# Loads in the order of use, engine orders from an adjusted plan, and masked copies on GpSimd, in a decoder layer on 8 cores

## The chip, the cores and the metric

One Trainium2 chip, all 8 cores. Each core computes one half (128 of 256 positions) of one of the four sequences, so cores 0 and 1 share a sequence, and so on. The cores do not exchange anything. The metric is the device time in microseconds of the slowest core; lower is better. The engines of a core are TensorE (PE), VectorE (DVE), ScalarE (ACT), GpSimd (POOL) and SyncE (SP), which only issues transfers here.

## The reference, cut to what matters

```python
# x: (4, 256, 256), ctx: (4, 256, 128); all float32
def attn(x):                                  # 16 heads of 16
    q, k, v = l2n(x @ Wq) / 4, l2n(x @ Wk), silu(x @ Wv)
    beta = sigmoid(x @ Wb)                    # (L, 16), one number per head
    for t in range(256):                      # delta rule, S: 16 x 16 per head
        delta = (v[t] - S.T @ k[t]) * beta[t]
        S = S + outer(k[t], delta)
        o[t] = S.T @ q[t]
    return (o * rsqrt(mean(o * o) + eps) * o_norm_weight) @ Wo
def ssm(ctx, z):                              # 256 channels, 16 states
    u = silu(causal_conv4(in_proj @ ctx) + conv_b)
    dt_lo, B, C = split(x_proj @ u)
    delta = softplus(dt_proj @ dt_lo + dt_b)
    state = state * exp(delta * A) + (delta * u) * B      # over the positions
    return (sum(state * C) + D * u) * silu(z)
def ffn(u):                                   # 2 shared and 16 routed experts of 176
    gates = normalised sigmoid scores of the best 4 of 16
    return u + sum(shared) + sum(gate_e * (relu(u @ w1_e + b1_e) @ w2_e + b2_e))
x = layernorm(x + attn(x))
x = layernorm(x + ssm(ctx, x))
x = layernorm(x + ffn(x))
```

## The kernel before, in words

**The delta rule** is computed in 16 chunks of 16 positions. For each chunk and head, products of K, K and Q (called P0 to P3, four chunks each) give the 16 x 16 triangular matrices. VectorE inverts all of them at once (solve0: seven steps of a product and a reduction, L1070 to L1077; solve1: two block products, L1083 to L1089; solve2: the scaling with beta and a transpose, L1096 and L1097). UW0 to UW3 on TensorE give U and W for four chunks each. VectorE makes from each W two copies masked by head (`tile_w`, L1147). GQ0 to GQ3 give what has to be taken off the transition and read-out matrices, and VectorE's top0 to top3 (L1158) put both into `steps`. The tile `steps` must hold, before that, masked copies of K and of the masked product M (`times`, L890: four activations of ScalarE, 128 x 1024 each). The recurrence then goes over the chunks: S0 to S14 on TensorE (L609), each followed by a copy mv1 to mv15 on ScalarE (L906). O0 to O3 are the outputs, then come the head norm (osq, osum, ors, on), the product with Wo (L709; Wo is scaled once by `wos`, L895) and the first layer norm (ln0, ln1, lnorm).

**The state-space part** runs beside it: convolution on VectorE, `u` on ScalarE, `rows` (B, C and the low-rank dt) on TensorE, which go to memory and come back spread over all partitions (`bc_b`, `bc_c`, 3 MB). Softplus is ScalarE's L839 to L845 and GpSimd's L504 to L506; GpSimd also makes `du` (L508) and the state inputs dbu 0 to 3 (L444); VectorE makes dbu 4 to 7. Each of eight rounds has a decay (ScalarE, L856), a scan (VectorE, L1044), a product with C (add, VectorE, L1050) and a sum over the states (TensorE, L582).

**The tail** is strictly in order: y, second norm, scores and gates, nine blocks of hidden units of 352 columns (hid on TensorE, L745; gated on VectorE, L1236 to L1244), seven groups of transposes (turn, L756, copied by ScalarE, L961), seven groups of output products (out, L767), the last norm.

**What sets the order.** A planner written in the kernel (class `Plan`, L95) holds for each step its engine, its cost in us and what it waits for. It plays the work through and takes, again and again, the step that can begin first; steps of the state-space part stand behind all others at a tie (`AHEAD`). For TensorE it also models that instructions come in blocks of 128 matmuls, 3.75 us apart at least. The result is one fixed list for each engine, in which the step is written out. `FILL` puts dummy matmuls of 512 columns ahead of eight steps (8 ahead of P0, 38 ahead of UW0, 9 ahead of wo1, 26 ahead of yT). The lists after the solve before the change, and after it:

```
VectorE before: vt UW0 UW1 scan0 top0 top1 UW2 scan1 UW3 scan2 top2 top3 add0 scan3 add1
  dbu4 scan4 osum0 dbu5 scan5 on0 add2 add3 ln0 dbu6 scan6 osum1 dbu7 on1 add4 scan7 ln1 add5 add6 lnorm z add7
VectorE after:  vt scan0 top0 add0 scan1 add1 top1 scan2 scan3 add2 add3 top2 dbu4 top3 dbu5
  scan4 scan5 osum0 dbu6 scan6 add4 on0 add5 osum1 dbu7 on1 ln0 add6 ln1 scan7 add7 lnorm z
```

**The transfers before**: SyncE issues xk (x transposed and Wk, 512 KB), const (178 KB), qvb (Wq, Wv and Wb with each column of Wb repeated 16 times, 768 KB), router, late, w1; ScalarE's queue issues ctx (256 KB), xproj, dtproj.

Of the kernel before, what the change touches and what calls it, by code (L numbers as in the profile page):

```python
# [90 lines left out]
def stage(name):  # L91

    return "ssm" if name in SSM else "else"


class Plan:


    def __init__(self):
        self.ops, self.turns, self.ins = {}, {}, {}  # L100
        self.order = {e: [] for e in ("pe", "act", "dve", "pool", "sp")}
# [70 lines left out]
def attention(op, eye, conv):  # L172

    k = op("pe", "k", 0, 1.9, takes=["k"], ins=8)
    k = op("act", "k", 0, .6, [k])
# [1206 lines left out]
```

## Time and profile before

| | |
|---|---|
| median of 3 runs | 141.72 us (141.26 to 142.17) |
| the profiled execution's own time | 141.84 us |
| its span, slowest core (core 6) | 139.5 us |
| spans of the eight cores | 137.4 to 139.5 us |
| TensorE matmul busy | 109.0 us (78%), 27.1 of it dummy matmuls |
| VectorE busy | 84.0 us (60%) |
| ScalarE busy | 50.5 us (36%) |
| GpSimd busy | 19.8 us (14%) |

The page's first part gives how long each engine was busy. That TensorE is busy most says little here, because a quarter of it is dummy work. What counts is the chain of waits, which follows from the last instruction back to what released it, and the view in order of time. In these views a bracket at the end of a row tells how long the engine was idle before it and what ended that; "issue" is idle time in which the engine waited for nothing that the profile shows. L and a number is a line of the kernel. The 2.3 us between the span and the device time lie around the kernel.

### The profile page before, as it was taken

Reading aid. Unit: us, or ns where it says so; the run is one execution under the profiler, and the core shown is the slowest. Engines: PE = TensorE matmul, PEld = TensorE weight load, DVE = VectorE, ACT = ScalarE, POOL = GpSimd, SP = SyncE. Lnnn points to the kernel's source line nnn. Section 1 sums busy time; section 2 is a strip of 40 time slices with the busy share of each in tenths; the row PEclk is TensorE's granted clock in tenths of the full one; section 3 lists DMA queues with packets and bytes.
Section 4 is the critical chain, followed back from the end, with each engine's and each line's share of the span. In section 5 each row is a group of like instructions: output and inputs, shape, how many; then the busy total and the mean of one; then the engine's idle time right before and its main releaser. Section 6 shows DMA issues by size and latency. Waiting matters only on the chain. (4 is left out here: it accounts for less than half of the span.)

```text
span 139.5 us, 3726 instructions; the slowest of 8 cores (137.4 to 139.5 us)
## 1 busy us (share of the span) xinstructions
PE 109.0 (78%) x1593; PEld 72.1 (52%) x1596; DVE 84.0 (60%) x162; ACT 50.5 (36%) x106; POOL 19.8 (14%) x19
## 2 busy tenths in 40 slices
PE   6489991999925925498996897529999998999950
PEld 2076561744404615366665763427444567788730
DVE  0035634389993596987999679984521877253021
ACT  3001896499935813065257503204001013011400
POOL 0000000000079999100000000030002000000001
PEclk9977999999996595555555559995999999999998
DMA  2999993000849860000000698998100000000001
GB/s 53 243 277 306 309 350 127 5 16 9 145 131 252 262 111 5 5 0 5 5 5 5 120 211 195 265 289 276 60 0 0 5 2 0 0 0 0 0 0 38
DMA packets 8650, 14.24 MB, mean 102 GB/s; under 512 B 641, under 2 KB 6331, under 8 KB 8507
## 3 DMA queue, kind: packets, MB, share of 16 engines
q1 hardware_dynamic: 8203, 13.64, 36.3%
q10 hardware_dynamic: 432, 0.38, 0.9%
q8 instruction: 12, 0.20, 0.6%
q14 instruction: 3, 0.02, 0.1%
HBM read 13.86 MB, written 0.16 MB: 101 GB/s over the span
## 5 line engine op out<-in xcount | busy, mean ns | idle before, releaser
L592 PE MATMUL bank<-zeros 128*128 128x512 bf16 x110 | 27.1, 400 | 1.4 <-DVE zeros L1248 1.2
L1044 DVE TENSOR_TENSOR_SCAN hst_all<-decay,hst_all 128x1024 f32<-128x1024 f32 x8 | 20.4, 2544 | 1.3 <-POOL hst_all L444 1.2
L592 PEld LDWEIGHTS bank<-zeros 128*128 128x128 bf16 x113 | 11.2, 101 | 14.6 <-issue 2.3
L856 ACT ACTIVATE decay<-delta,neg_a 128x255 f32<-128x255 f32 x32 | 13.6, 495 | 6.2 <-DVE hst_all L1044 4.7
L582 PE MATMUL bank<-hst_all,const 128*128 128x256 f32 x32 | 13.4, 576 | 2.8 <-DVE hst_all L1050 2.8
L745 PE MATMUL bank<-w,x3T 128*128 128x352 f32 x36 | 11.8, 464 | 0.0
L609 PE MATMUL bank<-mv,steps 64*32 64x16 f32 x496 | 9.7, 212 | 2.6 <-ACT mv L906 2.1
L514 POOL TENSOR_SCALAR ln_r<-ln_mv 128x1 f32<-128x1 f32 (+1 forms) x3 | 0.7, 222 | 77.4 <-DVEq L1007 41.3
L767 PE MATMUL bank<-w,hst_all 128*128 128x256 f32 (+1 forms) x50 | 11.6, 381 | 0.1
L582 PEld LDWEIGHTS bank<-hst_all,const 128*128 128x128 f32 x32 | 8.7, 290 | 5.3 <-DVE hst_all L1050 3.6
L444 POOL TENSOR_TENSOR hst_all<-du,bc_b 128x1024 f32<-128x1024 f32 x4 | 11.3, 2853 | 0.1
L609 PEld LDWEIGHTS bank<-mv,steps 64*32 64x32 f32 x496 | 8.1, 146 | 5.9 <-issue 2.9
L767 PEld LDWEIGHTS bank<-w,hst_all 128*128 128x128 f32 (+1 forms) x50 | 9.4, 190 | 2.1 <-ACT hst_all L961 0.4
L626 PE MATMUL bank<-early 128*128 128x256 f32 x32 | 8.6, 416 | 2.2 <-DMA early<-in_xk 2.2
L906 ACT ACTIVATE mv<-bank 128x64 f32<-128x64 f32 x16 | 3.5, 219 | 16.0 <-PE bank L609 12.5
L961 ACT ACTIVATE hst_all<-bank 128x512 f32<-128x512 f32 (+1 forms) x7 | 3.9, 551 | 14.5 <-PE bank L756 14.3
L626 PEld LDWEIGHTS bank<-early 128*128 128x128 f32 x32 | 6.2, 200 | 5.1 <-DMA early<-in_xk 3.1
L598 PE MATMUL bank<-vkp,tile_w 32*32 32x32 f32 x256 | 4.8, 237 | 4.4 <-issue 4.4
L1236 DVE TENSOR_TENSOR bc_b<-bank,early 128x352 f32<-128x352 f32 x9 | 4.7, 523 | 5.6 <-PE bank L745 5.0
L1158 DVE SCALAR_TENSOR_TENSOR steps<-bank,const,steps 128x256 f32<-128x256 f32 x16 | 6.6, 475 | 2.4 <-PE bank L598 2.4
L598 PEld LDWEIGHTS bank<-vkp,tile_w 32*32 32x32 f32 x256 | 4.1, 149 | 7.2 <-issue 7.2
L745 PEld LDWEIGHTS bank<-w,x3T 128*128 128x128 f32 x36 | 6.4, 190 | 2.6
(136 smaller groups left out, 140.7 us busy)
## 6 DMA issues: line engine op xcount, KB each, us to landing
w<-in_w SPq DMA_DIRECT2D x3, 1056.0 KB, 16.5
bc_b<-scr_x SPq DMA_DIRECT2D x4, 512.0 KB, 10.6
w<-in_w SPq DMA_DIRECT2D x1, 1664.0 KB, 18.4
early<-in_b SPq DMA_DIRECT2D x1, 1584.0 KB, 11.9
w<-in_w SPq DMA_DIRECT2D x1, 1536.0 KB, 22.2
bc_c<-scr_x SPq DMA_DIRECT2D x4, 256.0 KB, 11.7
early<-in_qvb SPq DMA_DIRECT2D x1, 768.0 KB, 10.0
late<-in_late SPq DMA_DIRECT2D x1, 528.0 KB, 10.9
```

What stands on the lines that cost most here:

```text
L444: return engine.tensor_tensor(h, du[:, :, :].unsqueeze(1).broadcast_to([P, NS, 2, L]), bc_b[:, NS * i:NS * i + NS, :].unsqueeze(2).broadca ...
L582: mm = pe.matmul(o[:, 0:2 * OWN].rearrange("p (e t) -> p e t", e=2), ident, hst[i % NH][:, n, :, L - OWN:L], start=(i == 0 and n == 0), st ...
L592: pe.matmul(bank[IDLE_BANK][:, 0:IDLE_N], zeros[:, 0:P], zeros[:, :], start=True, stop=True)
L598: mm = pe.matmul(o[to:to + TP, at], stationary[r].rearrange("p g n -> p (g n)"), moving[r], start=start, stop=True, skip_group_check=True)
L609: mm = pe.matmul(out_at(half, odd, slice(to, to + TP)), steps[r, odd, place(half, c), kind, :, :].rearrange("p g n -> p (g n)"), mv[r, 2 * ...
L626: mm = pe.matmul(to, w, xT[:, kt, :], start=(kt == 0), stop=(kt == KT - 1))
L745: mm = pe.matmul(o[:, 0:FB], x3T[:, kt, :], w1[:, kt, FB * j:FB * j + FB], start=(kt == 0), stop=(kt == KT - 1))
L767: pe.matmul(o[:, 0:D], hT[r, f, :], w2[r, f, :], start=(f == 0), stop=False)
L856: act.activation(decay[i % 2][:, n, e, 1:L], delta[:, e, 1:L], ACT.Exp, scale=neg_a[:, e, NS * i + n:NS * i + n + 1]).then_inc(s_decay, 1)
L1044: dve.tensor_tensor_scan(h, flat(decay[i % 2][:, :, :, :]), h, 0.0, ALU.mult, ALU.add).then_inc(s_scan, 1)
L1158: note(dve.scalar_tensor_tensor(out=to, in0=o, scalar=state_mask[:, HT * odd + g:HT * odd + g + 1], in1=to, op0=ALU.mult, op1=ALU.add))
L1236: link(dve.tensor_tensor(h, take(key)[:, 0:FB], b1[:, FB * j:FB * j + FB], ALU.add))
```

## The change

- **Transfers.** All early loads go on SyncE's queue, in this order: xk, wq (256 KB), const without the identity, ctx, wvb (Wv and the 16 columns of Wb), xproj, dtproj, the identity, router, late, w1. GpSimd spreads Wb's columns 16-fold (`wb`), and b waits for that. ScalarE issues no transfer.
- **Placement.** `times` and `wos` go from ScalarE to GpSimd. The masked copies of W go from VectorE to ScalarE (two activations of 128 x 128 for each group instead of one product of 128 x 256). The decays wait for delta only, not for du.
- **Order.** The costs in the plan are new, the loads are in it, `AHEAD` is replaced by a table of offsets (`LATER`) for 36 steps. `FILL` stays. From that table and the costs follow: TensorE `k q ssk ssq xe b P0 P1 P2 P3 rows v dt UW0 UW1 GQ0 GQ1 S0 UW2 UW3 S1 S2 S3 GQ2 GQ3 S4 sum0 ...`, where it was `k xe q ssk ssq b P0 P1 P2 v P3 rows dt UW0 UW1 GQ0 GQ1 UW2 S0 UW3 S1 ...`; GpSimd `wb times wos dt du dbu0 dbu1 dbu2 dbu3 ln yT fin`; in the FFN `hid0 to hid4 turn0 hid5 to hid8 turn1 to turn6 out0 to out6`, where turns and outputs stood between the blocks.

```diff
-            k = min(open_, key=lambda k: (ways[k][0], -way[k] - AHEAD[stage(k[1])]))
+            k = min(open_, key=lambda k: (ways[k][0] + LATER.get(k, 0.0), -way[k]))
...
-    times = op("act", "times", 0, 4.2, [a])
-    wos = op("act", "wos", 0, .7, [times])
+    times = op("pool", "times", 0, 6.0, [a])
+    wos = op("pool", "wos", 0, 1.0, [times])
...
             sp.dma_start(xk[:, :, :], xk_d.rearrange("(k p) n -> p k n", p=P)).then_inc(s_xk, 16)
-            sp.dma_start(const[:, :], const_d).then_inc(s_const, 16)
-            sp.dma_start(qvb[:, :, :], qvb_d.rearrange("(k p) n -> p k n", p=P)).then_inc(s_qvb, 16)
+            sp.dma_start(wq[:, :, :], wq_d.rearrange("(k p) n -> p k n", p=P)).then_inc(s_wq, 16)
+            sp.dma_start(const[:, 0:C_ALL - P], const_d[:, 0:C_ALL - P]).then_inc(s_const, 16)
+            sp.dma_start(cx[:, :], ctx_d).then_inc(s_ctx, 16)
+            sp.dma_start(wvb[:, :, :], wvb_d.rearrange("(k p) n -> p k n", p=P)).then_inc(s_wvb, 16)
...
@@ gpsimd
+            def times():
+
+                pool.wait_ge(s_kc, NQ)
+                pool.wait_ge(s_at, NQ)
+                for odd in range(2):
+                    for g in range(HT):
+                        m = time_mask[:, HT * odd + g:HT * odd + g + 1]
+                        pool.tensor_scalar(steps[:, odd, :, :, g, :], vkp[:, :, C:W3].rearrange("p m (k n) -> p m k n", k=2), m, None,
+                                           ALU.mult).then_inc(s_times, 1)
+                        pool.wait_ge(s_times, HT * odd + g + 1)
...
+            pool.wait_ge(s_wvb, 16)
+            pool.tensor_copy(wb.rearrange("p k (h n) -> p k h n", n=DH),
+                             wvb[:, :, D:D + H].unsqueeze(3).broadcast_to([P, KT, H, DH])).then_inc(s_wb, 1)
...
@@ scalar
+                if name[:2] == "UW":
+                    q = int(name[2])
+                    o = mn(take(f"R{q}")[:, 4 * CQ * DH:6 * CQ * DH])
+                    for g in range(HT):
+                        act.activation(tile_w[:, 2 * CQ * q:2 * CQ * q + 2 * CQ, g, :], o, ACT.Copy,
+                                       scale=head_minus[:, g:g + 1]).then_inc(s_tile_w, 1)
...
-            act.dma_start(cx[:, :], ctx_d).then_inc(s_ctx, 16)
-            act.dma_start(xproj[:, :, :], xproj_d.rearrange("(e p) k -> p e k", p=P)).then_inc(s_xproj, 16)
-            act.dma_start(dtproj[RTD:RTD + DR, :], dtproj_d).then_inc(s_dtproj, 16)
```

## Rows read from the trace of the kernel before

**Rows 1.** The chain that ended last: start us, us, what.
```profile
93.11 4.58 PE bank L582 x12
...
103.31 0.23 PE bank L716 x2
...
133.83 0.64 PE bank L772 x2
```

**Rows 2.** Timeline of TensorE's matmuls: start, us, what, [idle before, releaser].
```profile
1.18 4.01 PE L592 MATMUL bank<-zeros 128*128 128x512 bf16 x9 [1.18 <-DVE zeros L1248]
...
7.38 2.76 PE L626 MATMUL bank<-early 128*128 128x256 f32 x8 [2.19 <-DMA early<-in_xk]
...
19.09 2.01 PE L598 MATMUL bank<-ekq,tile_k 32*32 32x48 f32 x169
...
23.91 0.46 PE L598 MATMUL bank<-ekq,tile_k 32*32 32x48 f32 x23 [2.81 <-issue]
24.29 1.99 PE L626 MATMUL bank<-early 128*128 128x256 f32 x8
26.22 0.88 PE L598 MATMUL bank<-ekq,tile_k 32*32 32x48 f32 x64
...
53.70 0.58 PE L598 MATMUL bank<-vkp,tile_w 32*32 32x32 f32 x26 [4.11 <-issue]
```

**Rows 3.** Stretches: busy by engine, then granted clock, DMA share, GB/s.
```profile
7.00:10.00 3.00, 2.62 (x9) 2.16 (x10) 1.05 (x9) 0.00 (x0) 0.00 (x0) 0.74 0.96 271
...
95.00:97.20 2.20, 2.20 (x6) 1.50 (x6) 0.92 (x2) 1.70 (x2) 0.00 (x0) 0.50 0.76 250
97.20:98.00 0.80, 0.80 (x5) 0.42 (x5) 0.26 (x1) 0.00 (x0) 0.00 (x0) 0.99 0.54 186
```

**Rows 4.** Tile tt in the solve: durations ns min/median/max, first and last start.
```profile
L1076 DVE TENSOR_TENSOR two<-a_own,tt x7: 166/263/495, 28.8 to 32.1; 128x4 f32<-128x4 f32 x1, 128x16 f32<-128x16 f32 x1, 128x36 f32<-128x36 f32 x1, 128x64 f32<-128x64 f32 x1
L1077 DVE TENSOR_REDUCE tt<-two x7: 161/222/358, 29.0 to 32.6; 128x4 f32<-128x4 f32 x1, 128x8 f32<-128x16 f32 x1, 128x12 f32<-128x36 f32 x1, 128x16 f32<-128x64 f32 x1
L1083 DVE TENSOR_TENSOR two<-a_own,tt x2: 1030/1034/1037, 33.0 to 33.9; 128x512 f32<-128x512 f32 x2
...
L1097 DVE STREAM_TRANSPOSE at_g<-tt x1: 1080/1080/1080, 41.0 to 41.0; 128x512 f32<-128x512 f32 x1
```

**Rows 5.** Timeline of VectorE and GpSimd, 27 to 67 us.
```profile
27.69 1.09 DVE L1070 STREAM_TRANSPOSE a_own<-at_g 128x512 f32<-128x512 f32 x1
...
39.19 1.27 POOL L504 TENSOR_TENSOR sp_w<-sp_w,sp_z 128x512 f32<-128x512 f32 x1 [38.37 <-ACT sp_w L845]
...
47.38 4.35 DVE L1044 TENSOR_TENSOR_SCAN hst_all<-decay,hst_all 128x1024 f32<-128x1024 f32 x1 [1.21 <-POOL hst_all L444]
...
54.41 1.66 DVE L1158 SCALAR_TENSOR_TENSOR steps<-bank,const,steps 128x256 f32<-128x256 f32 x4 [1.13 <-PE bank L598]
...
56.65 2.28 DVE L1044 TENSOR_TENSOR_SCAN hst_all<-decay,hst_all 128x1024 f32<-128x1024 f32 x1
...
66.38 0.69 DVE L1050 TENSOR_TENSOR hst_all<-hst_all,bc_c 128x512 f32<-128x512 f32 x1 [0.32 <-DVE steps L1158]
```

**Rows 6.** GpSimd's L444 touching 47 to 50 us, then touching 50 to 53.7.
```profile
L444 POOL TENSOR_TENSOR hst_all<-du,bc_b x3: 2352/2358/4349, 44.9 to 49.5; 128x1024 f32<-128x1024 f32 x3
...
L444 POOL TENSOR_TENSOR hst_all<-du,bc_b x1: 4349/4349/4349, 49.5 to 49.5; 128x1024 f32<-128x1024 f32 x1
```

**Rows 7.** Timeline of ScalarE: the masked copies.
```profile
30.26 4.27 ACT L890 ACTIVATE steps<-vkp,const 128x1024 f32<-128x1024 f32 x4
```

**Rows 8.** Timeline of VectorE in the FFN.
```profile
115.52 0.52 DVE L1236 TENSOR_TENSOR bc_b<-bank,early 128x352 f32<-128x352 f32 x1
...
116.87 0.53 DVE L1236 TENSOR_TENSOR bc_b<-bank,early 128x352 f32<-128x352 f32 x1
```

**Rows 9.** Groups by line and shape: count, busy us, mean ns, idle before.
```profile
L767 PE MATMUL bank<-w,hst_all 128*128 128x256 f32 x48 | 11.1, 381 | 0.1
...
L1147 DVE TENSOR_TENSOR tile_w<-bank,const 128x256 f32<-128x256 f32 x4 | 1.7, 418 | 2.9 <-PE bank L663 2.6 <-DVE steps L1158 0.2
```

More of the change, by code:

```diff
@@ L77 @@
 BLOCK, FETCH = 128, 3.75
-SSM = ("decay", "dbu", "scan", "add", "sum", "bc")
-AHEAD = {"ssm": 0.0, "else": 20.0}
+W_ENGINE = "act"
+LOADS = dict(xk=5.4, wq=.9, const=.5, ctx=.9, wvb=1.0, rest=1.0, late=2.5)
 POOL_DBU = range(0, 4)
+LATER = {
+    ("act", "UW3", 0): -8, ("act", "decay", 0): 2.5, ("act", "decay", 1): 4, ("act", "decay", 6): 0.6,
+    ("act", "decay", 7): 4, ("act", "mv11", 0): 1.5, ("act", "mv13", 0): 1.5, ("act", "mv2", 0): -1, ("act", "mv3", 0): -2.5,
+    ("act", "ors0", 0): 1.5, ("dve", "add", 1): -0.3, ("dve", "conv", 0): 0.6, ("dve", "osum1", 0): -8,
+    ("dve", "scan", 4): 0.6, ("dve", "scan", 6): -4, ("dve", "top0", 0): -2.5, ("dve", "top2", 0): 1, ("pe", "GQ0", 0): -4,
[4 rows of a table added]
+}
 IDLE_BANK, IDLE_N = 7, 512
 FILL = {("k", 0): 9, ("P0", 0): 8, ("dt", 0): 8, ("UW0", 0): 38, ("wo1", 0): 9, ("yT", 0): 26, ("x3T", 0): 12, ("score", 0): 3}
-def stage(name):
-    return "ssm" if name in SSM else "else"
 class Plan:
@@ L213, in attention @@
         if c < NC - 1:
-            step.append(op("pe", f"S{c}", 0, .35, [copy[c], top[q], tw[(c + 1) // CQ]], ins=16))
+            step.append(op("pe", f"S{c}", 0, .4, [copy[c], top[q], tw[(c + 1) // CQ]], ins=16))
     done = []
@@ L246, in work @@
-    dt = op("pe", "dt", 0, 1.0, [dtlo], takes=["dt"], ins=2)
-    dt = op("act", "dt", 0, 4.0, [dt], frees=["dt"])
-    du = op("pool", "dt", 0, 5.0, [dt])
-    zero = op("dve", "zero", 0, .2)
+    loads, last = {}, None
+    for name, us in LOADS.items():
+        last = loads[name] = op("load", name, 0, us, [last])
+    wb = op("pool", "wb", 0, 1.0, [loads["wvb"]])
+    xe = op("pe", "xe", 0, 1.9, [loads["ctx"]], takes=["xe"], ins=4)
+    eye = op("dve", "eye", 0, .4, [loads["const"]])
+    conv = op("dve", "conv", 0, 3.7, [xe], frees=["xe"])
@@ L255, in work @@
-        scan[i] = op("dve", "scan", i, 2.35, [decay, dbu[i]])
-        add[i] = op("dve", "add", i, .65, [scan[i]])
-        sums[i] = op("pe", "sum", i, 1.0, [add[i], sums.get(i - 1)], takes=["ysum"] * (i == 0), ins=4)
+        dbu[i] = op("pool" if on_pool else "dve", "dbu", i, 2.85 if on_pool else 1.25, [du, bcs[NS * i // BCS], sums.get(i - NH), dbu.get(i - 1)])
+        scan[i] = op("dve", "scan", i, 2.35, [decay, dbu[i], scan.get(i - 1)])
+        add[i] = op("dve", "add", i, .65, [scan[i], add.get(i - 1)])
@@ L258, in work @@
+        sums[i] = op("pe", "sum", i, 1.9, [add[i], sums.get(i - 1)], takes=["ysum"] * (i == 0), ins=4)
+    silu = op("act", "silu", 0, 1.3, [decay, norms])
     y_out = op("dve", "y_out", 0, .6, [sums[NIT - 1]], frees=["ysum"])
     d = op("dve", "z", 0, .9, [lnorm])
-    a = op("act", "z", 0, .5, [d])
+    a = op("act", "z", 0, .5, [d, silu])
     d = op("dve", "gate", 0, .4, [a, y_out])
@@ L1358 @@
     shared = {k: np.ascontiguousarray(a) for k, a in shared.items()}
-    names = ("xk", "ctx", "const", "qvb", "xproj", "dtproj", "late", "router", "b1", "b2", "w1", "w2")
+    names = ("xk", "ctx", "const", "wq", "wvb", "xproj", "dtproj", "late", "router", "b1", "b2", "w1", "w2")
     in_maps = []
```

176 lines of the change are left out of this document (94 added, 82 removed), and 4 rows, old and new, of the table LATER.

## The prediction

> **What bounds the kernel now.** I read the chain that ended last, then the engines in order of time, then single tiles. The chain names what sets the end: the last state sums run from 93.11 to 97.70 us, dummy matmuls fill TensorE until 103.3, and from there to the end (FFN, last norm) TensorE is busy almost without a gap [rows 1]. So the change can win only ahead of the last sum, and every microsecond there counts once. Three stretches lie ahead of it. Until P0 at 19.09 TensorE works back to back from the landing of xk at 7.38 [rows 2]. Then P0 to P3, held 2.81 us by "issue" ahead of 23.91, with v (1.99 us) between P2 and P3 [rows 2]. From 27.69 VectorE alone sets the pace with the triangular solve, to 42.12 [rows 4, 5]. After it the scans, the recurrence and the copies share VectorE, TensorE and ScalarE.
>
> **1. Loads in order of use.** xk landed at 7.38 [rows 2], beside ctx (0.26 MB) on the other queue. Now everything waits behind xk on SP's queue, and wq (256 KB) stands where 768 KB stood. TensorE's first seven operations are the same ones in another order (k, q, ssk, ssq, xe, b, 8 fills), 11.71 us without a gap, so P0 moves only with k. At the 0.27 MB/us that all loads together got from 7 to 10 us [rows 3], ctx's share costs about 1.0 us; with part of const gone from beside it too I take -1.1 (bounds: -0.3, if xk is held by its own latency, to -1.8). The copy that spreads wb on GpSimd has some 4 us before b wants it: nothing; if that cover goes, b is late by the rest. The split ident part is wanted only after 40 us: nothing.
>
> **2. v and the rows behind P3.** The planner's lists, worked out from the costs and offsets in the diff, give TensorE "P0 P1 P2 P3 rows v dt". The stall comes after the same number of instructions, so P3 ends at 26.22+0.88-1.99 less 1.1, 24.0. On VectorE bt (1.02 us) now stands between P2 and P3, after the stall that used to hide it, and eats half. The solve begins at 25.5 instead of 27.69: -2.2 in all with step 1.
>
> **3. times and wos on GpSimd.** ScalarE loses 4.27 us of masked copies [rows 7], and its softplus begins at about 30 instead of 34.5. What GpSimd needs for a 128x1024 masked copy no row shows. Nearest are its two-input product of that size, 2.35 us, and ScalarE's copy, 1.07 [rows 6, 7]; one input instead of two speaks for the lower half, I take 1.6 each, 0.9 for wos. What matters is what this does to VectorE. GpSimd's second product ran its 2.35 us to 49.6; the scan issued at 47.38 lasted 4.35 instead of 2.28, that is, it stood until that product was over; the third product, begun at 49.5, lasted 4.35 too and ended 2.1 us after the scan [rows 5, 6]. They took turns. The masked accumulations with one input in PSUM at 54.41 took 1.66 for four of 256 elements beside the fourth product: not held [rows 5, 6].
> The copies begin at 26.0, when the last kc is there, which is when the solve begins. The solve is seven products of two SBUF inputs with a reduce behind each [rows 4]; each product that meets a running copy waits for it, and covers only its reduce and the gap (0.25). Four copies and wos: 1.0 + 3 x 1.35 + 0.6 = +5.7 us (bounds: 0, if one-input copies don't take turns, to +8.6 at 2.35 each).
> The Trainium skill (SBUF — State Buffer, section "Who interferes with whom") says that a VectorE instruction with two SBUF inputs contends with a GpSimd instruction that reads SBUF, and that the later one blocks fully; by it the copies do hold the products, as the rows show for two-input work. GPSIMD Engine Reference, section 3.1, gives 769 ns for 512 elements of one input; by an estimate from that a copy is 1.5 us and the term +5.3.
>
> **4. softplus, du and dbu on GpSimd inside the solve.** ScalarE's part of dt is ready at 34.7 instead of 39.1, and GpSimd's three steps, du and dbu 0 and 1 (1.27 each, then 2.35 [rows 5, 6]) fall on the four large products of the solve (1.03 each [rows 4]) instead of after it. With each engine taking its turn: solve0 ends 36.5; if VectorE keeps the turn for two products queued without a wait, the products end at 39.7 and 44.0, the last product (with beta) waits for dbu 0 until 46.3, and the solve's transpose ends at 48.0; if GpSimd gets in between every two, at 52.4. Without any turn-taking it would be 39.9. I take 48.0: 5.9 later than the 42.12 of before, where GpSimd began at 39.19.
>
> **5. Behind the solve.** Before, scan 0 lost 2.07 to GpSimd, and TensorE stood 4.11 us before 53.70 with "issue" while the broadcasts of bc_b and bc_c were landing or had just landed [rows 2, 5]. Both go: dbu 0 and 1 are done, and the broadcasts (2.8 us earlier) have landed by 48. tile_t to 49.35, decay 0 to 51.05, the rest of dbu 2 holds scan 0 to 53.65, top0 55.3, add 0 behind dbu 3 56.5, scan 1 to 58.8. In the profile scan 1 ends at 58.93 [rows 5]. So steps 1 to 5 come to -0.1; the late solve eats all that the order won.
> W on ScalarE takes two activations of about 0.28 for one VectorE product of 0.42 [rows 9], ahead of a chain in which VectorE is the later; the two behind this point save it 0.8 us. One top group (1.66) is still open, one add (0.69) is done: +1.0. The nine fills ahead of wo1 now stand behind sum 4 and hold ln1: +0.3. So 38.8 us (58.93 to 97.70) become 39.3: +0.5 (bounds: -3.5, if the about 4 us in which VectorE idles here close up, to +2.5).
>
> **6. The fills ahead of yT.** Behind the last add TensorE has one sum and 26 fills. Before, 12 matmuls ran from 93.11, the granted clock was 0.50 until 97.2 and 0.99 from there [rows 1, 3], and the fills took 0.23 us each. Now sums 5 and 6 run early; TensorE idles through ln1, scan 7 and add 7 (some 4 us), and the clock is at its low level (1.2 GHz) when the fills begin. At that level a fill takes 0.445 us [rows 2]. If 6 of 26 run so: +1.2 (bounds 0 to +5.5). Its cover (x_own, y_out) is shorter than the fills.
>
> **7. FFN.** All nine hidden blocks now come first, then turns 1 to 6, then all outputs. VectorE makes a block every 1.35 us [rows 8]: the ninth is done at 123.5. TensorE has 4 blocks and 3 turns to do after turn 0 and is at turn 4 at 121.0; it waits for blocks 8 and 9 and begins the outputs at 124.05; 48 matmuls in 11.1 [rows 9] and b2 0.65 end at 135.75, against 134.47 [rows 1]: +1.3 (0 to +2).
>
> **Sum:** -0.1 + 0.5 + 1.2 + 1.3 = +2.9 on the profiled execution's 141.84, 144.7; the median of the runs is 0.1 lower, so 144.6.
>
> **Rivals.** (a) GpSimd's one-input copies don't hold VectorE. Then solve0 ends at 30.8, softplus meets the last products only, the solve ends at 41 to 42, scan 0 stands about where dbu 1 lets it, and the last sum comes at 94: -3.7 + 1.2 + 1.3 = -1.2, 140.5. For it: the rows show turns only with two GpSimd inputs. Against: a GpSimd that reads SBUF at all is what the two cases share. Chance 0.2. (b) The other side, faster: no contention worth counting, because the copies take about 1.1 us and the solve's small products slip between them. It is decided at solve0: if its seven products lose under 1.5 us in all, the order's gain of 5 us at the last sum stands: -5.2 + 2.5, 139.0. Against it are the 2.07 us lost by scan 0. Chance 0.15. (c) GpSimd gets in between every two products: solve at 52.4, +3.3 on my sum, 148. Nothing in the rows speaks for either arbitration. Chance 0.2. (d) The order does nothing: TensorE's "issue" stalls, 4.11 and 2.81 us in [rows 2], set the pace, and early starts only lengthen them. Then only the start's 1 us, less the tail: 142. Chance 0.05. My forecast has 0.4.
>
> **Range and chances.** The likeliest case's own range is 143 to 146.5; (a), (b) and (c) reach from 139 to 148. I leave out a tenth at each side: 138.9 to 147.8. A measurement of this kernel tells 1% (1.4 us) from no change. Slower than 143.1: the forecast but for a sixth of it, and (c), 0.53. Faster than 140.3: (b) and half of (a), 0.25. Within 1%: the rest, 0.22.
>
> **What would show it.** Step 1: L626 begins at 6.3. Step 3: L1076 group means well above 0.26 (1 us for the first four), the masked copies on GpSimd 1.6 each or more. Step 4: L1097 ends near 48. Step 5: no long "issue" row in GQ1, scan 1 ends near 59. Step 6: fills behind the last sum longer than 0.23. Step 7: TensorE idle ahead of the last two groups of turns. The forecast is wrong if L1076 is unchanged; then (a) or (b) holds.

## The result, and the profile after

The changed kernel takes 149.82 us (median, 149.54 to 151.0) where the kernel before takes 141.94 (141.26 to 147.11) on the same chip: ratio 1.0541, interval 1.0456 to 1.0626. It is slower, as forecast, but by 7.9 us and not by 2.9, and lies outside the range (138.9 to 147.8).

In some executions two or more cores show a mean granted clock under 0.79 and the time is longer (4 of the 46 executions of the kernel before whose clocks are on record); such slow executions are mostly left out of the ratios, but the changed kernel has 2 to 6 such cores in every one of its six, so that its ratio holds them.

The first view is the span and mean granted clock of each core.

```profile
core 0: 140.7 us, clock 0.851
core 1: 143.6 us, clock 0.844
core 2: 147.5 us, clock 0.734
...
core 5: 147.9 us, clock 0.734
```

Cores 0 and 1 never showed the level of 0.81 that is told of below, and took 140.7 and 143.6 us where the same cores took 138.3 and 137.5 before; the slowest core took some 4 us more than core 1. Stretches of core 2 after (busy by engine, granted clock, DMA share, GB/s) show where the clock falls:

```profile
8.00:9.00 1.00, 1.00 (x7) 0.87 (x6) 0.08 (x1) 0.17 (x1) 0.00 (x0) 1.00 0.81 201
9.00:10.00 1.00, 1.00 (x4) 0.32 (x2) 0.00 (x0) 0.60 (x1) 0.09 (x1) 0.91 0.89 262
10.00:12.00 2.00, 2.00 (x6) 1.23 (x6) 0.04 (x1) 1.55 (x3) 0.52 (x1) 0.81 0.96 290
...
115.00:135.00 20.00, 20.00 (x80) 14.88 (x79) 9.86 (x31) 4.12 (x8) 0.00 (x0) 0.81 0.00 1
```

It is 1.00 until about 9 us, 0.81 from 10 us, and 0.81 still in the FFN. The Trainium skill (TensorE: Matmul & The Clock Gate, Part 1) tells of a peak-current limit that takes a die to 13/16 of the full clock when three of its cores run dense matmuls; the level agrees, but here cores 0 and 1 of the same die never went to it.

The rest of the loss is easiest read on core 1, which never showed 0.81. TensorE on core 1 after (start, us, what, [idle before, releaser]):

```profile
7.02 5.17 PE L680 MATMUL bank<-early 128*128 128x256 f32 x16 [1.82 <-DMA early<-in_xk]
...
18.32 2.01 PE L648 MATMUL bank<-ekq,tile_k 32*32 32x48 f32 x169
23.59 1.97 PE L648 MATMUL bank<-ekq,tile_k 32*32 32x48 f32 x87 [3.26 <-issue]
...
48.54 1.19 PE L728 MATMUL bank<-ekq,const 128*128 128x256 f32 x2 [4.43 <-issue]
...
56.17 0.41 PE L659 MATMUL bank<-mv,steps 64*32 64x16 f32 x16 [3.27 <-issue]
...
89.61 3.25 PE L642 MATMUL bank<-zeros 128*128 128x512 bf16 x9
92.70 1.03 PE L765 MATMUL bank<-late,sq_q 128*128 128x256 f32 x4
93.56 1.89 PE L632 MATMUL bank<-hst_all,const 128*128 128x256 f32 x8
98.34 1.72 PE L632 MATMUL bank<-hst_all,const 128*128 128x256 f32 x4 [2.88 <-DVE hst_all L1098]
99.84 6.92 PE L642 MATMUL bank<-zeros 128*128 128x512 bf16 x26
...
125.39 0.55 PE L812 MATMUL bank<-const,bc_b 128*128 128x128 f32 x3 [0.57 <-DVEq L1289]
126.75 0.55 PE L812 MATMUL bank<-const,bc_b 128*128 128x128 f32 x3 [0.81 <-DVEq L1289]
127.14 10.96 PE L823 MATMUL bank<-w,hst_all 128*128 128x256 f32 x50
```

k and q run in a row (x16). P0 is 0.8 us earlier than in [rows 2], which show core 6, yet P2 resumes at 23.59, hardly before the 23.91 there. The "issue" waits behind the solve are still there, 4.43 and 3.27 us. Nine dummy matmuls stand ahead of wo1 (L765), the last sum waits 2.88 us for VectorE, the 26 dummy matmuls take 6.92, and TensorE waits twice ahead of turns. GpSimd on core 1 after:

```profile
26.76 13.71 POOL L536 TENSOR_SCALAR steps<-vkp,const 128x1024 f32<-128x1024 f32 x4 [16.18 <-ACT vkp L940]
40.56 1.56 POOL L543 TENSOR_SCALAR late<-late,const 128x512 f32<-128x512 f32 x1
42.20 1.27 POOL L524 TENSOR_TENSOR sp_w<-sp_w,sp_z 128x512 f32<-128x512 f32 x1
```

And VectorE on core 1 after:

```profile
27.43 0.46 DVE L1124 TENSOR_TENSOR two<-a_own,tt 128x4 f32<-128x4 f32 x1
...
30.20 0.82 DVE L1124 TENSOR_TENSOR two<-a_own,tt 128x144 f32<-128x144 f32 x1
...
39.95 1.08 DVE L1145 STREAM_TRANSPOSE at_g<-tt 128x512 f32<-128x512 f32 x1
...
50.12 4.34 DVE L1092 TENSOR_TENSOR_SCAN hst_all<-decay,hst_all 128x1024 f32<-128x1024 f32 x1 [8.53 <-POOL hst_all L459]
...
93.83 0.42 DVE L1224 TENSOR_TENSOR late<-late,bank 128x256 f32<-128x256 f32 x1 [3.08 <-PE bank L765]
...
95.19 2.29 DVE L1092 TENSOR_TENSOR_SCAN hst_all<-decay,hst_all 128x1024 f32<-128x1024 f32 x1
```

The four masked copies took 13.71 us together, 3.4 each. The solve hardly felt them: of its products only two are longer than before by more than 0.1 us, 0.46 and 0.82. It ended at 41.03, before the 42.12 of [rows 4]. But GpSimd came to softplus only at 42.20, where it had been there at 39.19 [rows 5]; so scan 0 waited until 50.12 (47.38 in [rows 5]), and was held to 4.34 all the same. Late, VectorE waits 3.08 us for wo1 in front of ln1, and scan 7 stands behind ln1.

Means over the eight cores of one profiled execution each, in us (the kernels are told of below); "P0" and "scan 0" are their starts, "fills" is from the end of the last sum to the start of yT, FFN from the first hidden block to b2:

| kernel | P0 | solve ends | scan 0 | last sum ends | fills | FFN | ratio to before (interval) |
|---|---|---|---|---|---|---|---|
| before | 19.2 | 43.1 | 48.3 | 96.7 | 5.45 | 26.65 | 1 |
| after | 16.6 | 40.2 | 49.3 | 99.2 | 6.75 | 27.41; 30.55 at 0.81 | 1.0541 (1.0456, 1.0626) |
| e1_times_act | 16.6 | 39.9 | 48.5 | 98.7 | 7.01 | 30.56 | 1.0523 (1.0472, 1.0574) |
| e3_loads_only | 17.0 | 43.0 | 48.2 | 96.5 | 5.49 | 26.66 | 1.0006 (0.9948, 1.0064) |
| e4_xe_second | 16.6 | 40.7 | 49.8 | 99.1 | 6.41 | 27.41 | 1.0259 (1.0188, 1.0330) |
| e9_no_wo1_fills | 16.7 | 40.7 | 49.8 | 96.6 | 5.87 | 27.40 | 1.0040 (0.9996, 1.0084) |
| e8_norm_only | 16.7 | 40.6 | 49.7 | 95.2 | 5.45 | 27.41 | 0.9939 (0.9882, 0.9996) |
| e6_norm_after_scan | 16.3 | 40.4 | 49.5 | 94.9 | 5.45 | 26.30 | 0.9791 (0.9699, 0.9883) |
| e7_split_copies | 16.6 | 41.5 | 45.5 | 91.0 | 5.45 | 26.29 | 0.9523 (0.9443, 0.9604) |
| e10_half_yT_fills | 16.7 | 41.4 | 45.6 | 91.1 | 3.37 | 26.30 | 0.9375 (0.9265, 0.9485) |

### The profile page after: what moved, and what is told of

Its sections match the earlier page's. It is cut to its first block, busy times and chain, and to the rows that moved or that the text cites. A ratio compares the mean times of both kernels' runs of the same rounds, so it can differ in the third digit from the quotient of the medians.

```text
span 147.9 us, 3739 instructions; the slowest of 8 cores (140.7 to 147.9 us)
## 1 busy us (share of the span) xinstructions
PE 118.3 (80%) x1596; PEld 77.1 (52%) x1596; DVE 84.8 (57%) x158; ACT 48.2 (33%) x109; POOL 37.8 (26%) x25
## 4 chain that ended last, share of the span: by engine, by line
PE 48%; DVE 20%; POOL 15%; issue 14%; POOLq 0%; DVEq 0%; ACT 0%; ACTq 0%
PE bank L642 14%; POOL steps L536 9%; PE bank L823 9%; PE bank L801 9%; DVE hst_all L1092 7%; DVE steps L1201 4%; PE bank L680 4%; PE bank L632 3%; DVE hst_all L459 2%; PE bank L812 2%; PE bank L765 2%; PE bank L648 2%; DVE hst_all L1098 2%; POOL hst_all L459 2%; PE bank L689 1%
## 5 line engine op out<-in xcount | busy, mean ns | idle before, releaser
L642 PE MATMUL bank<-zeros 128*128 128x512 bf16 x113 | 34.0, 467 | 1.2 <-DVE zeros L1291 1.2
L1092 DVE TENSOR_TENSOR_SCAN hst_all<-decay,hst_all 128x1024 f32<-128x1024 f32 x8 | 22.3, 2810 | 9.0 <-POOL hst_all L459 8.5
L555 POOL TENSOR_SCALAR ln_r<-ln_mv 128x1 f32<-128x1 f32 (+1 forms) x3 | 2.8, 923 | 80.9 <-DVEq L1055 44.7
L642 PEld LDWEIGHTS bank<-zeros 128*128 128x128 bf16 x113 | 12.9, 116 | 19.6 <-issue 18.1
L536 POOL TENSOR_SCALAR steps<-vkp,const 128x1024 f32<-128x1024 f32 x4 | 13.4, 3356 | 16.4 <-ACT vkp L940 16.1
L632 PE MATMUL bank<-hst_all,const 128*128 128x256 f32 x32 | 12.4, 531 | 2.5 <-DVE hst_all L1098 2.5
L801 PE MATMUL bank<-w,x3T 128*128 128x352 f32 x36 | 13.6, 538 | 0.0
L823 PE MATMUL bank<-w,hst_all 128*128 128x256 f32 (+1 forms) x50 | 13.3, 436 | 0.0
L823 PEld LDWEIGHTS bank<-w,hst_all 128*128 128x128 f32 (+1 forms) x50 | 11.0, 223 | 1.9
L632 PEld LDWEIGHTS bank<-hst_all,const 128*128 128x128 f32 x32 | 7.8, 260 | 4.4 <-DVE hst_all L1098 3.0
L728 PE MATMUL bank<-ekq,const 128*128 128x256 f32 x8 | 4.9, 710 | 4.2 <-issue 4.2
L648 PE MATMUL bank<-ekq,tile_k 32*32 32x48 f32 x256 | 4.3, 236 | 4.3 <-issue 4.3
```

Of the source, the lines that this page charges most:

```text
L536: pool.tensor_scalar(steps[:, odd, :, :, g, :], vkp[:, :, C:W3].rearrange("p m (k n) -> p m k n", k=2), m, None, ALU.mult).then_inc(s_time ...
L632: mm = pe.matmul(o[:, 0:2 * OWN].rearrange("p (e t) -> p e t", e=2), ident, hst[i % NH][:, n, :, L - OWN:L], start=(i == 0 and n == 0), st ...
L642: pe.matmul(bank[IDLE_BANK][:, 0:IDLE_N], zeros[:, 0:P], zeros[:, :], start=True, stop=True)
L648: mm = pe.matmul(o[to:to + TP, at], stationary[r].rearrange("p g n -> p (g n)"), moving[r], start=start, stop=True, skip_group_check=True)
L801: mm = pe.matmul(o[:, 0:FB], x3T[:, kt, :], w1[:, kt, FB * j:FB * j + FB], start=(kt == 0), stop=(kt == KT - 1))
L823: pe.matmul(o[:, 0:D], hT[r, f, :], w2[r, f, :], start=(f == 0), stop=False)
```

## The experiments

**The masked copy and the port it shares.** A program of its own on one core, which computes nothing of the layer: GpSimd runs copies and products of the kernel's shapes, VectorE small products and reduces beside them.

```diff
...
+pool.tensor_scalar(steps[:, i, :, :, 0, :], vkp[:, :, 16:48].rearrange("p m (k n) -> p m k n", k=2), x[:, 0:1], None, ALU.mult)
...
+dve.tensor_tensor(small_c[:, 0:64], small_a[:, 0:64], small_b[:, 0:64], ALU.mult)
+dve.tensor_reduce(small_c[:, 64:72], small_c[:, 0:64].rearrange("p (a b) -> p a b", b=8), mybir.AxisListType.X, ALU.add)
...
```

> A kernel of its own on one core that computes nothing of the layer: sections, each with two GpSimd operations alone (masked copy with the strides of times, the same contiguous, with an immediate, plain copy, two-input product, all 128x1024; a 128x512 scaling in place), then VectorE's small product-and-reduce pairs (64 elements) and 128x512 products alone, then both side by side. Theory A (a one-input GpSimd operation with a scalar from memory is simply slow): masked copy alone 2.8 to 2.9 us, product 2.35. Theory B (it is slow only beside VectorE): alone 1.6 us. On the port: theory C (only two-input GpSimd operations hold VectorE): small products at their own length beside masked copies, held beside products. Theory D (both kinds hold it): each small pair that meets a GpSimd operation waits for its end in either case.

Alone, two masked copies of 128x1024 took 5.78 us, 2.9 each, strided or contiguous alike (5.62 with an immediate factor); two plain copies 2.14; two two-input products 4.75; two scalings of 128x512 3.22. In order of time, GpSimd and VectorE in the program:

```profile
47.62 5.87 POOL L63 TENSOR_SCALAR steps<-vkp,x 128x1024 f32<-128x1024 f32 x2 [8.35 <-DVEq L88]
...
48.12 0.77 DVE L92 TENSOR_TENSOR small_c<-small_a,small_b 128x64 f32<-128x64 f32 x1
...
50.72 1.10 DVE L92 TENSOR_TENSOR small_c<-small_a,small_b 128x64 f32<-128x64 f32 x1
...
66.88 4.84 POOL L72 TENSOR_TENSOR pc<-pa,pb 128x1024 f32<-128x1024 f32 x2 [0.80 <-DVEq L88]
...
67.39 1.99 DVE L92 TENSOR_TENSOR small_c<-small_a,small_b 128x64 f32<-128x64 f32 x1
```

A small product takes 0.23 us. Issued at 48.12 beside the masked copy begun at 47.62 it was done at 48.89, 1.3 us after the copy's own start; the products after it ran freely, until the second copy. Beside the two-input product it stood until that was over (1.99). So a copy is 2.9 us and holds VectorE's small products for about its first 1.3 us only. The Trainium skill (SBUF — State Buffer, "Who interferes with whom") calls the ports that the two engines share an exclusive lock, and has the later one blocked for the whole instruction (it says this of VectorE's two-port modes); the two-input rows look like that, the rows of the masked copy do not.

**The copies on ScalarE.** In the changed kernel all of `times` stands behind the table load on ScalarE, and wos behind neg_a.

```diff
+PLAN.order["act"].insert(PLAN.order["act"].index(("tables", 0)) + 1, ("times", 0))
+PLAN.order["act"].insert(PLAN.order["act"].index(("neg_a", 0)) + 1, ("wos", 0))
...
```

> The changed kernel with times and wos back on ScalarE (times behind the table load ahead of softplus, wos behind neg_a); all else, the order too, as changed. Theory A (slow masked copies on GpSimd are what makes softplus, and with it decay 0, W's copies and scan 0, late): GpSimd's softplus begins at about 40.1 instead of 42.2, scan 0 about 2.1 us earlier than in the changed kernel, the second scan is held less, 2 to 3 us off the changed kernel's time, about 147. Theory B (the order costs the time, the copies only fill idle time of GpSimd): within 0.7 us of the changed kernel.

149.41 us, -0.4: theory B's size, and not the 2 to 3 us of theory A. GpSimd got to softplus at 40.5 in the mean instead of 41.4 and scan 0 came 0.9 us earlier, since the copies now ran before softplus on ScalarE. What is taken off the late engine is laid on the path ahead of it. All eight cores of the profile were at 0.81 in the FFN, as the slowest ones of the changed kernel were.

**The old tail.** The two offsets that put all hidden blocks first are taken out (turn 1, out 0), so that turns and outputs stand between the blocks again.

```diff
-    ("pe", "out", 0): 1.5, ("pe", "ssq", 0): -1.5, ...
-    ("pe", "turn", 1): 1, ("pe", "v", 0): 1.5, ("pool", "wb", 0): 4,
+    ("pe", "ssq", 0): -1.5, ...
+    ("pe", "v", 0): 1.5, ("pool", "wb", 0): 4,
```

> The changed kernel without the two offsets for turn 1 and out 0: hidden blocks, turns and outputs of the FFN interleaved again, nearly as before. Theory A (TensorE waits for VectorE's last gated blocks): from the first hidden block to the bias product 0.7 to 1.3 us shorter, time 0.7 to 1.3 us less than the changed kernel. Theory B (the tail's length goes by TensorE's clock alone): no difference on a core at the same clock. Theory C (hidden blocks in one dense row bring the lower clock of 0.81 in the FFN on some cores): fewer cores show it here, and the time falls by 4 us or more.

150.51 us (ratio 1.0583, 1.0546 to 1.0619), no gain in time. On the cores at full clock the FFN took 26.29 instead of 27.41, on those at 0.81 it took 30.88 instead of 30.55. The order costs 1.1 us at full clock and nothing at 0.81, where TensorE is the slower engine throughout.

**The loads alone.** The kernel before, with the new transfers and wb, its order kept.

```diff
-            sp.dma_start(const[:, :], const_d).then_inc(s_const, 16)
-            sp.dma_start(qvb[:, :, :], qvb_d.rearrange("(k p) n -> p k n", p=P)).then_inc(s_qvb, 16)
+            sp.dma_start(wq[:, :, :], wq_d.rearrange("(k p) n -> p k n", p=P)).then_inc(s_wq, 16)
+            sp.dma_start(const[:, 0:C_ALL - P], const_d[:, 0:C_ALL - P]).then_inc(s_const, 16)
+            sp.dma_start(cx[:, :], ctx_d).then_inc(s_ctx, 16)
...
```

> The kernel before with the new transfers alone (xk, wq, const, ctx, wvb, xproj, dtproj, identity on SyncE's queue, wb spread by GpSimd), the order of every engine as before. Theory A (xk lands earlier by what ctx took beside it): first K product 0.3 to 1.1 us earlier, and the time less by that, 140.8 to 141.5. Theory B (the slowest core is one on which xk lands late anyway): no difference, within 0.3 us of before. Theory C (ctx now lands behind k and holds xe, which still stands second): up to 1 us slower.

142.62 us, ratio 1.0006: no gain. P0 comes 2.2 us earlier in the mean, the solve ends where it did. TensorE on core 3:

```profile
16.63 2.01 PE L610 MATMUL bank<-ekq,tile_k 32*32 32x48 f32 x169
23.77 0.68 PE L610 MATMUL bank<-ekq,tile_k 32*32 32x48 f32 x23 [5.13 <-issue]
24.38 3.40 PE L642 MATMUL bank<-early 128*128 128x256 f32 x8
```

P0 began 1.7 us before the 18.29 of the same core before, and the "issue" wait grew there from 3.15 to 5.13. The wait does not end at one fixed time (22.5 to 23.9 us over the cores here, 22.9 to 24.7 before), but its end moved by 0.7 in the mean, 23.8 to 23.2, where P0 moved by 2.2. The rest went behind it: v, between P2 and P3, took 3.5 us in the mean instead of 2.9, 3.40 in the row above where [rows 2] have 1.99, as it now ran at a low clock (0.60 granted from 24.4 to 28 us on core 3). So P3 ended at 28.2 in both kernels. This is the mechanism of rival (d), for this one stall.

**xe between k and q.** The changed kernel with one edit in TensorE's list.

```diff
+_pe = PLAN.order["pe"]
+_first = [("k", 0), ("xe", 0), ("q", 0), ("ssk", 0), ("ssq", 0), ("b", 0)]
...
+PLAN.order["pe"] = _first + _pe[6:]
```

> The changed kernel with TensorE's first six steps in the order of before (k xe q ssk ssq b); all else as changed. In the changed kernel the granted clock of six of eight cores falls to 0.81 between 9 and 11 us, while k and q run back to back, and stays there to the end; the FFN then takes 30.6 us instead of 27.4. Theory A (k and q back to back on the cores at once bring that clock): no core at 0.81 in the profile, FFN 27.4 on all, time 145 to 146. Theory B (it comes from elsewhere in the change, or from denser work later): cores at 0.81 as in the changed kernel, time within 0.7 us of it.

145.84 us (145.6 to 146.22), 4.0 less than the changed kernel, and no core with a mean clock under 0.79 in 4 executions. The later kernels with xe second do show such cores now and then: over all of them, 7 of 36 executions, against 19 of 20 with k and q in a row behind the nine dummy matmuls (this counts the next experiment too). Core 2 in the stretches that fell before:

```profile
9.00:10.00 1.00, 1.00 (x6) 0.90 (x5) 0.00 (x0) 0.00 (x0) 0.42 (x1) 1.00 0.94 288
10.00:12.00 2.00, 2.00 (x7) 0.96 (x6) 0.00 (x0) 1.08 (x2) 0.19 (x1) 1.00 1.05 331
...
115.00:135.00 20.00, 18.62 (x88) 14.51 (x89) 8.95 (x26) 4.12 (x8) 0.00 (x0) 1.00 0.00 1
```

**The other way round.** The kernel before, with the new loads, in the order k, q, ssk, ssq, xe, b.

```diff
...
+_pe = PLAN.order["pe"]
+_first = [("k", 0), ("q", 0), ("ssk", 0), ("ssq", 0), ("xe", 0), ("b", 0)]
...
+PLAN.order["pe"] = _first + _pe[6:]
```

> The kernel before with the new transfers (as the loads-only kernel) and TensorE's first six steps in the new order k q ssk ssq xe b; all else as before. Theory A: cores at 0.81 from about 10 us on, FFN 30.5 instead of 26.65 on them, 145 to 147 where loads only gave 142.6. Theory B: all cores at full clock in the FFN, 141.5 to 142.6.

Five of six executions had four to six cores with mean clocks of 0.72 to 0.76 and took 146.7 to 147.7 us, the sixth had none and took 140.95. With the loads alone and the old order, two of ten executions had two such cores. The profiled execution was the sixth, so that no trace shows the drop in this kernel, only the mean clocks do. The order brings the drop by itself, in either kernel; the one execution without it was no slower than those of the old order.

**What in that order does it.** First the changed kernel without the nine dummy matmuls ahead of k, then with five more of them between k and q.

```diff
-FILL = {("k", 0): 9, ("P0", 0): 8, ...
+FILL = {("P0", 0): 8, ...
```

> The changed kernel without the nine dummy matmuls ahead of k (1.18 to 5.2 us); k, q, ssk, ssq, xe, b as in the changed kernel. Theory: what takes the clock to 0.81 is k and q in a row, 16 matmuls of real data, on several cores at once; the dummy matmuls multiply zeros and count for little. Then cores at 0.81 stay in every run and the time stays near 149.8 (up to 1 us more, if k now starts at the low clock). Rival: the whole stretch of zeros, k and q counts; without its first 4 us no core falls and the time is 145.8 or a little more, with FFNs of 27.4 us.

```diff
-FILL = {("k", 0): 9, ("P0", 0): 8, ...
+FILL = {("k", 0): 9, ("q", 0): 5, ("P0", 0): 8, ...
```

> The changed kernel with five more dummy matmuls (1.1 us) between k and q, as long as xe was there. Theory: light work between k and q is enough, xe did it because it parted them; no core at 0.81, 145.8 plus at most 1.1. Rival: a part between them does nothing if TensorE does not pause, and the kernel with xe second was spared by its wait of 0.27 us for ctx; then cores at 0.81 stay in every run, 149.8 to 151.

Without the fills: 145.97 us, ratio 1.0314 (1.0226 to 1.0402), no core under 0.79 in 4 executions. My theory for it falls. With fills between: 146.77, ratio 1.0323 (1.0195 to 1.0451); four of 5 executions show no such core, one (149.76 us) has cores 4 to 7 longer, at mean clocks of 0.78 to 0.81. There the theory holds, but for that one. TensorE on core 0 without the fills, then on core 2 with fills between:

```profile
4.84 5.82 PE L680 MATMUL bank<-early 128*128 128x256 f32 x16 [4.84 <-DMA early<-in_xk]
```

```profile
5.20 1.99 PE L680 MATMUL bank<-early 128*128 128x256 f32 x8
7.03 1.24 PE L642 MATMUL bank<-zeros 128*128 128x512 bf16 x5
8.11 1.89 PE L680 MATMUL bank<-early 128*128 128x256 f32 x8
```

Without the fills, k and q took 5.82 us for what took 3.98 on core 2 of the changed kernel: part of them ran slower. With zeros between, no pause was there at all, so a pause isn't needed.

The kept traces narrow it further, since the cores fall by pairs (0 and 1, 2 and 3, and so on): in each of the 56 cases on record of a core pair with a mean clock under 0.765 on one core, it is under 0.77 on the other. Here are k and q on cores 2 and 3 of the changed kernel, which fell, and on cores 6 and 7 of the one with the old tail, which did not:

```profile
5.34 3.98 PE L680 MATMUL bank<-early 128*128 128x256 f32 x16
4.57 3.72 PE L680 MATMUL bank<-early 128*128 128x256 f32 x16
```

```profile
5.36 3.72 PE L680 MATMUL bank<-early 128*128 128x256 f32 x16 [0.27 <-DMA early<-in_xk]
6.87 5.41 PE L680 MATMUL bank<-early 128*128 128x256 f32 x16 [1.91 <-DMA early<-in_xk]
```

Core 6 ran them as fast as core 3 and kept its clock. Over the four profiled executions with k and q in a row behind the fills, both cores of each of the nine pairs that fell took 3.6 to 4.6 us for the 16; in each of the seven pairs that did not fall one core took 5.2 to 5.8. Without the fills every core took 5.3 or more and none fell. So what the falls share is 16 matmuls of real data in a row that run fast on both cores of a pair. That fits every trace kept; that it is the cause is a reading of them. Why xe, which is real data too, parts them as well as zeros do is open, but in the profile with xe second TensorE also waited 0.2 to 1.5 us for ctx ahead of xe on seven of the eight cores, and no profile with xe second is free of that wait.

**ln1 and the fills ahead of wo1.** On the kernel with xe second: the nine fills taken out; ln1 moved behind scan 7 and add 7; and both ln1 moved and the tail interleaved (as in the old tail above).

```diff
-FILL = {..., ("UW0", 0): 38, ("wo1", 0): 9, ("yT", 0): 26, ...
+FILL = {..., ("UW0", 0): 38, ("yT", 0): 26, ...
```

```diff
+_dve = PLAN.order["dve"]
+_dve.remove(("ln1", 0))
+_dve.insert(_dve.index(("add", 7)) + 1, ("ln1", 0))
```

> The kernel with xe second (145.84), without the nine dummy matmuls ahead of wo1; everything else as there. Theory: they stand ahead of a product that VectorE waits for (2.05 us in front of ln1), so scan 7 and the last sum come 2.05 us earlier: 143.8. The part of the gain of e8 that this does not give is ln1's own time and the low clock of the fills ahead of yT. Rival: the fills only keep the clock up; without them wo1, sum 5 and sum 6 and the 26 fills run at the low level and give it back: 145.5 or more.

> The kernel with xe second, with one more edit: ln1 stands behind scan 7 and add 7 in VectorE's list; the tail keeps all nine hidden blocks ahead of the turns. It splits the 6.3 us that the two edits together (ln1 and the interleaved tail) took from 145.84. Theory: VectorE's wait of 2.05 us for wo1 ahead of ln1, and ln1 itself ahead of scan 7 (1.2 us), leave the path of the last sum, and the 26 fills ahead of yT begin without a gap behind a busy TensorE, so they take 5.8 instead of 7.9 us: together about -5.2, 140.6; the tail is worth 1.1 only. Rival: the placement of ln1 gives the 3.2 us at the last sum and no more, the rest of the fills' time was the tail's: 142.6.

> The changed kernel with k xe q, the interleaved tail, and ln1 on VectorE behind scan 7 and add 7 instead of ahead of them. Theory A (VectorE waits 3.1 us for wo1 behind sum 4 and nine fills, with scan 7 queued behind): last sum 2.5 to 3 us earlier than in the kernel with k xe q alone, tail 1.1 shorter, 3.5 to 4 us less. Theory B (the fills ahead of yT or the norm take it up again): only the tail's 1.1 us is won.

Against 1.0259: without the fills 1.0040, -3.1 us; ln1 moved 0.9939, -4.5; ln1 moved and the tail interleaved 0.9791, -6.6. VectorE's wait ahead of ln1 went from 2.05 us to 0.74 with the fills gone (core 7 of each); moved, ln1 waits 0.17 on core 6 and not to be seen on the others, behind work that had to be done anyway. In both the last sum is earlier (2.5 and 3.9) and the 26 fills are shorter, 5.78 us instead of 7.91 on core 7 (with the nine fills gone, they stay long on two cores). The clock shows why. Stretches of core 7 with xe second:

```profile
97.40:99.20 1.80, 1.79 (x4) 1.32 (x5) 1.16 (x4) 0.00 (x0) 0.54 (x1) 0.50 0.94 320
99.30:103.00 3.70, 3.70 (x10) 1.33 (x9) 2.01 (x6) 1.70 (x2) 0.00 (x0) 0.50 0.78 266
103.00:107.20 4.20, 4.20 (x20) 1.97 (x19) 0.00 (x0) 0.00 (x0) 0.00 (x0) 0.93 0.01 3
```

After 2.88 us of idling the last sum and ten fills ran at 0.50. The tail's share (0.9939 to 0.9791, 2.1 us with intervals of 0.8 and 1.3 to each side) holds the 1.1 us that the FFN rows show.

**Two copies on each engine.** To that, the even half of the copies stays on GpSimd, the odd half goes to ScalarE between `rows` and v, with wos behind neg_a.

```diff
+PLAN.order["pool"].remove(("wos", 0))
+PLAN.order["act"].insert(PLAN.order["act"].index(("rows", 0)) + 1, ("times", 0))
+PLAN.order["act"].insert(PLAN.order["act"].index(("neg_a", 0)) + 1, ("wos", 0))
...
-                for odd in range(2):
-                    for g in range(HT):
...
+                for g in range(HT):
+                    link(pool.tensor_scalar(steps[:, 0, :, :, g, :], vkp[:, :, C:W3].rearrange("p m (k n) -> p m k n", k=2),
+                                            time_mask[:, g:g + 1], None, ALU.mult))
...
```

> As the kernel with ln1 behind scan 7, with two of the four masked copies of times on ScalarE between rows and v, the other two on GpSimd, wos on ScalarE. Theory A (GpSimd free too late for softplus is what delays delta, decay 0 behind it on ScalarE, and with it W's copies and scan 0): softplus begins on GpSimd when ScalarE is done, 36.5 to 37.5 instead of 42.2, scan 0 4 to 5 us earlier, time 2.5 to 5 us less. Theory B (scan 0's start is not what the end hangs on): within 1 us of the kernel without the split.

135.57 us (135.09 to 135.99), ratio 0.9523: faster than both kernels, and 3.8 us faster than without the split. Scan 0 moved by -4.0 and the last sum by -3.9. ScalarE, GpSimd and VectorE on core 7, a fence each:

```profile
28.71 2.19 ACT L956 ACTIVATE steps<-vkp,const 128x1024 f32<-128x1024 f32 x2
```

```profile
26.90 2.87 POOL L547 TENSOR_SCALAR steps<-vkp,const 128x1024 f32<-128x1024 f32 x1 [16.53 <-ACT vkp L951]
...
37.89 1.28 POOL L537 TENSOR_TENSOR sp_w<-sp_w,sp_z 128x512 f32<-128x512 f32 x1 [5.06 <-ACT sp_w L912]
```

```profile
46.18 4.35 DVE L1113 TENSOR_TENSOR_SCAN hst_all<-decay,hst_all 128x1024 f32<-128x1024 f32 x1 [3.45 <-POOL hst_all L472]
```

GpSimd now waits 5.06 us for ScalarE ahead of softplus, where it had been the late one. The solve grew in turn, from 14.7 to 15.7 us in the mean: softplus now falls into it, and the product with beta took 1.59 us on core 7 where it takes 0.69 in the changed kernel, until GpSimd's second softplus step was over.

**Half the fills ahead of yT.** To that, 13 instead of 26.

```diff
-... ("wo1", 0): 9, ("yT", 0): 26, ...
+... ("wo1", 0): 9, ("yT", 0): 13, ...
```

> The kernel with the copies split (135.57), with 13 dummy matmuls ahead of yT instead of 26. In its trace the 26 run from 92.19 to 97.96, and the factor that yT turns is ready at 95.06. Theory: TensorE comes straight from sums 5 to 7 and the clock stays at its full level over a gap of half a microsecond; yT begins at 95.1 instead of 97.8: 132.9. Rival: with the fills gone the clock falls between yT and the hidden blocks, and yT's later fills and the first hidden blocks run at the low level: the gain is half of that or none, 134.5 to 137.

134.47 us (132.94 to 136.16), ratio 0.9375: the lowest here, but the intervals of this one and the last overlap, so that it is not shown to be faster. By the profiles yT comes 2.1 us sooner behind the last sum, and the granted clock from 90 to 110 us stays 1.00, which speaks against the rival.

## Why the prediction was right or wrong

The steps of the prediction against the means over the eight cores; "with xe second" is the changed kernel without the low clock:

| stretch | put | measured | with xe second |
|---|---|---|---|
| to the end of scan 1 (steps 1 to 5) | -0.1 | +1.2 | +1.6 |
| from there to the end of the last sum (step 5) | +0.5 | +1.3 | +0.8 |
| the fills (step 6) | +1.2 | +1.3 | +1.0 |
| from there to the first hidden block | 0 | +0.2 | 0.0 |
| FFN (step 7) | +1.3 | +0.8 on two cores, +3.9 on the six at 0.81 | +0.8 |

**Step 1, loads and a new order: failed where it put the order at nothing.** k begins 1.2 us earlier in the mean (6.6 to 5.4), as said (-1.1), but P0 2.6, because on five other cores than the one read q had waited 0.4 to 2.5 us for the large transfer. It didn't matter: by the loads alone an earlier P0 is lost in the "issue" wait and in a slower v. But the step also says that TensorE's operations "are the same ones in another order", and gives that order no term. The exchange of xe and q brought the granted clock of 0.81 on 2 to 6 cores, 4.0 us, half of the loss. No row of before shows that level, and no other step or rival had it; with xe second the kernel would have stood within the range.

**Step 2, v and rows behind P3: right in what it brings.** Together with step 1, -2.2 was put on the start of the solve. It came 2.3 earlier on the core read (27.69 to 25.41) and 3.2 in the mean. That the loads give nothing of this without the order was missed (28.7 before, 28.8 with the loads alone): the wait's end moves little, and what is behind it counts, the more so since v runs there at a low clock.

**Step 3, copies on GpSimd: failed, in both its terms.** A copy is 2.9 us and not 1.6, above my upper bound of 2.35, since I took one input to be cheaper than two. The estimate of 1.5 us from GPSIMD Engine Reference, section 3.1, of the Trainium skill falls with it; the measurement decides. The hold is 1.3 us of each and seldom meets a product; its +5.7 was about +0.7. It was VectorE that held GpSimd: behind its large products the last two copies took 4.26 and 3.44 us, 2.1 in all over four of 2.9. Rival (a) was nearer on this point.

**Step 4, softplus inside the solve: failed.** It needed GpSimd free at 34.7; it was free at 42.1 on core 1. The solve didn't end at 48.0 but at 40.2 in the mean, and what came late was dbu 0: scan 0 at 49.3, 1.0 later than before. Splitting the copies gives 3.8 us back; there softplus does fall into the solve, and costs it 1.0 us and not 5.9.

**Step 5, behind the solve: failed, by two errors that partly cancel.** It took the 2.07 us that scan 0 lost and the "issue" wait of 4.11 to be gone; scan 0 took 4.34 again, and waits of 4.43 and 3.27 are there. For the nine fills that hold ln1 it put +0.3. The wait was 3.08 us on core 1, with scan 7 queued behind it, and the runs give 3.1 us for the fills and 4.5 for the place of ln1 (1.0 of this is step 6's). I counted the fills at full speed, not that they stand behind sum 4 at a low clock, 3.25 us for nine, nor that scan 7 is behind ln1 on VectorE. Against that, with ln1 moved, the stretch from scan 1 to the last sum takes 34.1 us instead of 37.2 before: idle time closed up by 3.0, which the step had only as its bound of -3.5. That its +0.5 is near the +0.8 with xe second is luck.

**Step 6, the fills at the low clock: right.** +1.2 was put; the stretch went from 5.45 to 6.75 in the mean, +1.3; on cores 0 and 1, +0.5 and +1.1. Its cause, the idling ahead of the last sum, is the 2.88 us in the row of L632.

**Step 7, FFN order: right, size off.** +1.3 put, +0.8 measured (26.65 to 27.41) against the order of before; TensorE waits 0.57 and 0.81 ahead of the last two groups, as described.

**Rival (d)** had the smallest chance, 0.05, and is right for the loads alone (1.0006), but not for the order, which moved the solve.

**The account.** The sum was +2.9. With the FFN of the six cores at 0.81 the stretches come to +7.9, and 3.1 of it is what the clock adds in the FFN alone. Without the clock the kernel is 2.6% slower (1.0259, +3.7 us), near the forecast, but by luck: the term that was to make it slow, the held solve (+5.9), was a solve that ended 2.9 us earlier, and late softplus and ln1 took its place. One after the other, xe second, ln1 moved, the tail interleaved and the copies split took 4.0, 4.5, 2.1 and 3.8 us off, each in the kernel with those before it, and what is left of the change is 6.8 us faster than before (0.9523). How these 6.8 fall on v and rows behind P3, the masked copies of W on ScalarE and the decays that no longer wait for du is open: no run takes them apart.

## What to carry to other kernels

An engine that gets work moved to it can be late for its next task, and here that task set the price, and not the products that the work might hold: ask first when the receiving engine is wanted next. Dummy matmuls are part of a queue: when an order is changed, look at what they now stand in front of. And when an order of dense matmuls changes on all cores, look at the granted clock of each core before any wait.

## What the runs showed of the hardware

- GpSimd's scaling of 128x1024 by a factor for each partition takes 2.9 us, longer than its two-input product of that size (2.4) and than ScalarE's (1.07); a plain copy takes 1.07.
- That scaling holds VectorE's small two-input products only until about 1.3 us after its start (0.23 us became 0.77 and 1.10); GpSimd's two-input product holds them to its end (1.99). In the other direction, the copies behind VectorE's large products in the changed kernel took up to 4.26 us.
- A granted clock of 0.81 came at about 10 us, always on both cores of a pair, and was still there in the FFN, which takes 30.55 us at it instead of 27.41. It came in 19 of 20 executions with 16 matmuls of k and q in a row behind the dummy ones, and cores under 0.79 came in 7 of 36 with xe between.
- TensorE's "issue" wait in P2 ends at 23.8, 23.2 and 22.8 us in the mean with P0 at 19.2, 17.0 and 16.6 (before, loads alone, changed): an earlier P0 mostly lengthens it.
